# A three-layer gated graph network: the orders ahead of step 4 changed, the first tile loaded in quarters

## What was changed

On both loading queues the first tile's x comes in quarters of one graph, each with its own semaphore, for the two halves. On SP the load of adjacency 2 moves behind the transpose of tile 1, and the load of x 1 of batch 1 moves behind step 0's `turn` and the first `x_t` load. On PE step 1's hidden product waits for adjacency 1, no longer 2. On ACT `wgi_hi(0)` moves ahead of the norms of tile 1, and one norm of tile 3 moves behind `r_sigmoid(0, 1)`. On DVE `split_wgi` moves ahead of `agg_lo(0, 0)`, the zeros in `fold_ps` are made behind `reset(0, 0)`, and cast 2 compares with them.

```diff
--- before.py
+++ after.py
@@ -150,7 +150,8 @@
         first_T_ready = [sem(f"first_T_ready{j}") for j in range(TILES)]
         nat_ready = [sem(f"nat_ready{j}") for j in range(TILES)]
         adj_ready = [sem(f"adj_ready{j}") for j in range(TILES)]
-        head_x = [[sem(f"head_x{j}{part}") for part in range(2)] for j in range(2)]
+
+        head_x = [[sem(f"head_x{j}{q}") for q in range(QUAD)] for j in range(2)]
         whh_loaded, wih_loaded, next_loaded = sem("whh_loaded"), sem("wih_loaded"), sem("next_loaded")
         out_stored = [sem(f"out_stored{j}") for j in range(TILES)]
         turns_begun, casts_begun = sem("turns_begun"), sem("casts_begun")
@@ -292,8 +293,9 @@
                 if new := due(XT_LOAD_AT, kind, b, t, ahead=0):
                     load_xt(*new)
 
-            for j in range(2):
-                sp.dma_start(x_nat[:, j, 0:TILE // 2], x_dram[0, j][:, 0:TILE // 2]).then_inc(head_x[j][0], 16)
+            for q in (0, 2):
+                sp.dma_start(x_nat[:, 0, q * P:(q + 1) * P], x_dram[0, 0][:, q * P:(q + 1) * P]).then_inc(head_x[0][q], 16)
+            sp.dma_start(x_nat[:, 1, half(0)], x_dram[0, 1][:, half(0)]).then_inc(head_x[1][0], 16)
             sp.dma_start(w_raw[:, 0:WHH_AT], packed[:, 0:WHH_AT]).then_inc(wih_loaded, 16)
             load_adj(0, 0)
             sp.dma_start(w_raw[:, W_NEXT_AT:PACKED], packed[:, W_NEXT_AT:PACKED]).then_inc(next_loaded, 16)
@@ -302,17 +304,19 @@
             sp.wait_ge(head_lo, parts_to(0))
             turn_into_hT(0)
             load_x(0, 3)
-            load_adj(0, 2)
             sp.wait_ge(head_lo, parts_to(1))
             turn_into_hT(1)
+            load_adj(0, 2)
             load_adj(0, 3)
             sp.wait_ge(head_lo, parts_to(2))
             turn_into_hT(2)
             load_x(1, 0)
             sp.wait_ge(head_lo, parts_to(3))
             turn_into_hT(3)
+            for t in range(2):
+                slot(HEAD, 0, t)
             load_x(1, 1)
-            for t in range(FIRST):
+            for t in range(2, FIRST):
                 slot(HEAD, 0, t)
             with sp.Fori(0, batches - 3) as b:
                 for t in range(FIRST, FIRST + STEPS):
@@ -363,7 +367,7 @@
                 wait(pe, h_ready, steps_to(b, t - 2))
                 if kind == HEAD and t == 1:
 
-                    pe.wait_ge(adj_ready[2], 1)
+                    pe.wait_ge(adj_ready[1], 1)
                 if final(kind, t):
                     for part in range(2):
                         product(half_n(part), whh, hT[:, l, j, :, half(part)], 2)
@@ -569,8 +573,9 @@
                 nc.scalar.activation(w_fold[:, l - 1, :], folded(l), ACT.Copy,
                                      scale=WSCALE).then_inc(fold_copied, 1)
 
-            for j in range(2):
-                act.dma_start(x_nat[:, j, TILE // 2:TILE], x_dram[0, j][:, TILE // 2:TILE]).then_inc(head_x[j][1], 16)
+            for q in (1, 3):
+                act.dma_start(x_nat[:, 0, q * P:(q + 1) * P], x_dram[0, 0][:, q * P:(q + 1) * P]).then_inc(head_x[0][q], 16)
+            act.dma_start(x_nat[:, 1, half(1)], x_dram[0, 1][:, half(1)]).then_inc(head_x[1][2], 16)
             act.dma_start(w_raw[:, WHH_AT:W_NEXT_AT], packed[:, WHH_AT:W_NEXT_AT]).then_inc(whh_loaded, 16)
             act.dma_start(x_nat[:, 2, :], x_dram[0, 2]).then_inc(x_loaded[2], 16)
             act.wait_ge(const_made, 3)
@@ -578,11 +583,11 @@
             head_relu()
             head_first_tile()
             whh_hi()
+            wgi_hi(0)
             for q in range(QUAD):
                 head_norm(1, q)
             agg_hi(0, 0)
             head_first_hi(1)
-            wgi_hi(0)
             copy_folded(1)
             copy_folded(2)
             act.wait_ge(fold_copied, 2)
@@ -596,10 +601,11 @@
             agg_hi(0, 1)
             z_sigmoid(0, 0)
             tanh(0, 0)
-            for q in range(QUAD - 1):
-                head_norm(3, q)
+            head_norm(3, 0)
+            head_norm(3, 1)
             r_sigmoid(0, 1)
-            head_norm(3, QUAD - 1)
+            head_norm(3, 2)
+            head_norm(3, 3)
             head_first_hi(3)
             agg_hi(0, 2)
             z_sigmoid(0, 1)
@@ -647,10 +653,13 @@
 
             def head_cast(j):
 
-                dve.wait_ge(head_zero, 1)
+                if j < 2:
+                    dve.wait_ge(head_zero, 1)
+                else:
+                    dve.wait_ge(zero_made, 1)
                 dve.wait_ge(adj_loaded[j], 16)
                 nc.vector.tensor_tensor(adj16[:, j, :, :].rearrange("p q t -> p (q t)"), adj_raw[:, j, :],
-                                        n_ps[:, 1, :], ALU.not_equal).then_inc(adj_ready[j], 1)
+                                        n_ps[:, 1, :] if j < 2 else fold_ps[:, :], ALU.not_equal).then_inc(adj_ready[j], 1)
 
             def cast_adj(b, j):
 
@@ -740,8 +749,8 @@
                 if j >= 2:
                     dve.wait_ge(x_loaded[j], 16)
                 for q in range(QUAD):
-                    if j < 2 and q % 2 == 0:
-                        dve.wait_ge(head_x[j][q // 2], 16)
+                    if j == 0 or (j == 1 and q % 2 == 0):
+                        dve.wait_ge(head_x[j][q], 16)
                     done = nc.vector.bn_stats(stats[:, j % 2, q, :], x_nat[:, j, q * P:(q + 1) * P])
                 done.then_inc(stats_made, 1)
 
@@ -789,15 +798,17 @@
                                     ALU.mult).then_inc(bias_ready, 1)
             head_stats(2)
             head_moments(2)
+            split_wgi()
             agg_lo(0, 0)
             head_first_lo(1)
-            split_wgi()
             head_cast(1)
             head_stats(3)
             head_moments(3)
             dve.wait_ge(bias_ready, 2)
             dve.wait_ge(head_hidden, 1)
             reset(0, 0)
+            dve.wait_ge(wlo_ready, 2)
+            nc.vector.memset(fold_ps[:, :], 0.0).then_inc(zero_made, 1)
             head_first_lo(2)
             agg_lo(0, 1)
             head_cast(2)
@@ -807,11 +818,7 @@
             agg_lo(0, 2)
             slot(HEAD, 0, 2)
             slot(HEAD, 0, 3)
-            dve.wait_ge(wlo_ready, 2)
-            nc.vector.memset(fold_ps[:, :], 0.0).then_inc(zero_made, 1)
-            slot(HEAD, 0, 4)
-            slot(HEAD, 0, 5)
-            for t in range(TILES + 2, FIRST):
+            for t in range(TILES, FIRST):
                 slot(HEAD, 0, t)
             with dve.Fori(0, batches - 3) as b:
                 for t in range(FIRST, FIRST + STEPS):
```

## The program it belongs to

```python
A = (adj != 0).astype(x.dtype)
h = jnp.maximum(_layernorm(x, axis=-1), 0.0)
for i in range(3):
    m = h @ weight[i]
    aggr = jnp.einsum('bst,bsd->btd', A, m)
    gi = aggr @ w_ih.T + b_ih          # split into i_r, i_z, i_n
    gh = h @ w_hh.T + b_hh             # split into h_r, h_z, h_n
    r = sigmoid(i_r + h_r); z = sigmoid(i_z + h_z)
    n = tanh(i_n + r * h_n)
    h = (1 - z) * n + z * h
out = x + h
```

## Baseline

| | |
|---|---|
| median of 3 executions | 434.97 us (434.52 to 436.55) |
| the profiled execution | 434.77 us |
| its span, first to last instruction | 432.9 us |
| instructions | 8306, of them PE 2530 matmuls and 2530 weight loads |
| busy PE, weight load, DVE, ACT, POOL | 424.8, 215.6, 329.8, 343.7, 344.1 us |
| DMA | 59.59 MB in 120693 packets |

### One profiled run, no edit

The page is one execution under the profiler, slowest core; times in us unless marked ns, Lnnn a source line. Parts: engine busy times, 40 slices in busy tenths (PEclk is TensorE's granted clock), DMA queues, the critical chain, the costliest instruction groups (busy, mean ns, idle before and its releaser), DMA issues.

```text
span 432.9 us, 8306 instructions
## 1 busy us (share of the span) xinstructions
PE 424.8 (98%) x2530; PEld 215.6 (50%) x2530; DVE 329.8 (76%) x706; ACT 343.7 (79%) x621; POOL 344.1 (79%) x373
## 2 busy tenths in 40 slices
PE   7999999999999999999999999999999999999996
PEld 3445454545454545454545454545454545454543
DVE  6878898778777778777878777878787778676665
ACT  6878987888788877888878887788877888766764
POOL 3888798778987799868998689886899778976465
PEclk9999999999999999999999999999999999999999
DMA  6598463884448943486526864368542874344432
GB/s 202 145 193 218 102 140 83 195 210 105 121 91 205 181 104 102 123 206 158 119 96 137 229 128 105 105 161 213 111 120 73 195 207 82 99 95 102 95 76 73
DMA packets 120693, 59.59 MB, mean 138 GB/s; under 512 B 103520, under 2 KB 104544, under 8 KB 120672
## 3 DMA queue, kind: packets, MB, share of 16 engines
q1 hardware_dynamic: 119952, 58.48, 56.2%
q10 hardware_dynamic: 720, 0.86, 0.6%
HBM read 25.76 MB, written 8.39 MB: 79 GB/s over the span
## 4 chain that ended last, share of the span: by engine, by line
PE 92%; ACT 2%; DVE 2%; DMA 2%; POOL 1%; issue 1%; DVEq 0%; SPq 0%; ACTq 0%; POOLq 0%
PE agg_ps L347 10%; PE n_ps L331 9%; PE r_ps L333 9%; PE r_ps L332 9%; PE r_ps L331 9%; PE n_ps L333 9%; PE n_ps L332 9%; PE z_ps L333 9%; PE z_ps L332 9%; PE z_ps L331 9%; DMA nat<-hT 1%; DMA x_nat<-in_x 1%; ACT r_buf L504 0%; ACT normed_ps L452 0%; DVE stats L745 0%
## 5 line engine op out<-in xcount | busy, mean ns | idle before, releaser
L885 POOL TENSOR_TENSOR p_buf<-z_buf,h 128x512 f32<-128x512 f32 x96 | 121.1, 1262 | 5.8 <-ACT z_buf L509 4.7
L701 DVE SCALAR_TENSOR_TENSOR n_ps<-z_buf,n_ps 128x512 f32<-128x512 f32 x95 | 66.1, 696 | 74.3 <-ACT n_ps L514 74.0
L866 POOL TENSOR_TENSOR hT<-h,hT 128x512 f16<-128x512 f32 x64 | 74.1, 1158 | 59.4 <-ACT hT L520 58.6
L514 ACT ACTIVATE n_ps<-n_ps,w_raw 128x512 f32<-128x512 f32 x95 | 63.0, 664 | 43.8 <-PE n_ps L333 43.8
L504 ACT ACTIVATE r_buf<-r_ps,bias_rz 128x512 f32<-128x512 f32 x96 | 66.1, 688 | 25.0 <-PE r_ps L333 22.1
L665 DVE TENSOR_TENSOR aggT<-agg_ps,aggT 128x512 f16<-128x512 f32 x96 | 65.9, 687 | 16.1 <-ACT aggT L500 16.0
L714 DVE SCALAR_TENSOR_TENSOR n_ps<-n_ps,bias_hn,r_buf 128x512 f32<-128x512 f32 x95 | 71.7, 754 | 1.3 <-ACT r_buf L504 1.2
L709 DVE TENSOR_TENSOR h<-p_buf,n_ps 128x512 f32<-128x512 f32 x94 | 64.5, 686 | 4.1 <-POOL p_buf L885 0.9
L509 ACT ACTIVATE z_buf<-z_ps,bias_rz 128x512 f32<-128x512 f32 x95 | 65.1, 685 | 1.6
L347 PEld LDWEIGHTS agg_ps<-adj,nat 128*128 128x128 f16 x768 | 50.8, 98 | 25.2 <-DVE adj L652 2.0
L500 ACT ACTIVATE aggT<-agg_ps 128x512 f16<-128x512 f32 x96 | 56.4, 587 | 7.5 <-PE agg_ps L347 6.8
(11 more groups left out here) (117 smaller groups left out, 814.0 us busy)
## 6 DMA issues: line engine op xcount, KB each, us to landing
adj_raw<-in_adj SPq DMA_DIRECT2D x32, 256.0 KB, 3.1
x_out<-in_x_t SPq DMA_DIRECT2D x32, 256.0 KB, 2.9
out<-x_out SPq DMA_DIRECT2D x31, 256.0 KB, 2.2
x_nat<-in_x SPq DMA_DIRECT2D x29, 256.0 KB, 2.9
nat<-hT SPq DMA_TRANSPOSE x64, 3.1
hT<-nat SPq DMA_TRANSPOSE x32, 3.1
x_nat<-in_x ACTq DMA_DIRECT2D x2, 128.0 KB, 3.0
x_nat<-in_x SPq DMA_DIRECT2D x2, 128.0 KB, 2.7
```

Source lines behind the costliest of these rows:

```text
L701: nc.vector.scalar_tensor_tensor(n_ps[:, p, :], z_buf[:, p, :], 1.0, n_ps[:, p, :], ALU.subtract, ALU.mult).then_inc(q_ready, 1)
L866: nc.gpsimd.tensor_tensor(hT[:, l + 1, j, 1, :], h32[:, l + 1, j, :], hT[:, l + 1, j, 0, :], ALU.subtract).then_inc(lo_ready, 1)
L885: made = nc.gpsimd.tensor_tensor(p_buf[:, p, cols], z_buf[:, p, cols], h32[:, l, j, cols], ALU.mult)
```

## Forecast, written ahead of the run

TensorE is fully busy from step 4's start at 28.58 us, so only the head counts. 0.46 (holes closed) + 0.3 (quarters) = 0.76 us, giving a median of 434.2 us, range 433.1 to 435.2.

## On the chip

New time over old: 0.9972, so close to no change.

The changed kernel takes 433.76 us (median of 11 executions, 433.34 to 434.44), the kernel before 434.97 us (434.52 to 436.55, 11 executions): ratio 0.9972, 95% interval 0.9964 to 0.9981, 1.2 us faster. The profiled execution has a span of 432.2 us for 432.9. In it step 4 begins at 27.81 us for 28.58, and that difference of 0.77 us is the whole difference of the two spans (432.94 and 432.17).

A forecast was written before the change was run, and what follows sets the result against it.

The forecast's parts named there:

- PE bound from step 4 on, so only its start counts: From 28.58 us TensorE is always busy, so the end moves only as the start of step 4's aggregation does.
- the first rival: Ahead of step 4, the fetch misses the state transpose, which lands at 26.9: gain 1.43 us, time 433.5; chance 0.30.
- The two holes close and 0.46 us is kept: PE's head holes of 0.37 and 0.60 us close; 0.46 us is kept, 0.51 goes to a new hole.
- The reset of step 1 is held by POOL's product: On VectorE the reset follows step 0's new state, which waits for POOL's product until 18.40: reset at 19.05 for 19.51.
- Memset and moved loads cost and give nothing: Memset fits VectorE's idle 0.50 us before 15.34, costing at most 0.1; two SP loads behind transposes hold nothing on the path.
- Quarters: 0.3 us: Quarter loads of the first tile's x start the head's chain 0.3 us earlier, moving everything behind it.
- the 0.5 us that the prediction worked out from that fit: Alternative gain for the quarters: last quarter there at 3.34, first statistic at 2.9; set aside for the trace's rows.
- The loads issued 0.45 us later hold no engine: In the head, weights, adjacencies and x 2 are issued 0.45 us later; no engine waited for weight or adjacency transfers themselves.
- The state transpose takes 4.4 us because of a fetch: Ahead of step 4, an instruction fetch on the same DMA engines, between 26.0 and 26.5, delays the landing from 3.1 us.
- The prediction's reading that only fetches explain late landings: The two late transposes, of 4.4 and 5.0 us, each had a fetch; 33 without one had a median of 3.1.
- The fetch is tied to TensorE's place in its program and moves with it, so step 4 gains what PE gains: Fetch moves 0.46 us with PE, transpose 0.3; they still collide, landing at 28.05, so step 4 gains 0.46 us.

The follow-up runs named there:

- the swap: Changed kernel with VectorE's reset of step 1 moved between the two halves of step 0's new state: 433.14 us, ratio 0.9959 to the kernel before.
- loads_back: Changed kernel with adjacency 2 and x 1 of batch 1 loaded at their old places on SP: 433.87 us, ratio 0.9975 to the kernel before.
- before_short_warm: Kernel before, with TensorE's first twelve 512-column warming matmuls as 48 of 128 columns: 434.15 us, ratio 0.9986 to the kernel before.

## Looking back

### Why the prediction was right, and where a step of it missed

- *PE bound from step 4 on, so only its start counts.* Right: 0.77 us at that start, and as much in the span. The forecast was 0.76, and 434.2 for 433.76. That 0.76 and 0.77 agree so closely is luck. The forecast took its 0.76 from PE, which came 0.94 us earlier (26.75 for 27.69) and then waited longer. What set the start was the transpose: it was issued 0.77 us earlier, where about 0.6 was forecast, and took 4.4 us again. The medians differ by 1.2 us; the forecast is just under the interval's lower end (0.8 us), and the measured median lies nearer to the first rival's 433.5 than to 434.2. The fetch's place differs between executions, which is where I look for the rest, but the runs don't show how often it does in the kernel before.
- *The two holes close and 0.46 us is kept.* The holes closed; 0.65 us was kept of what isn't the quarters' (20.33 - 19.38 - 0.3), with a new hole of 0.39 for 0.51. The term of 0.46 was too small: I priced the split's move on PE alone, and VectorE's order gained too. From tile 2's statistics to tile 3's moments it needed 4.46 us before and 4.32 after, and POOL's product, which releases the reset, followed 0.14 us earlier.
- *The reset of step 1 is held by POOL's product.* Right, 17.96 and 18.57; the swap took it away and the hole with it.
- *Memset and moved loads cost and give nothing.* Right for the memset (14.58, in the idle stretch) and, by loads_back, for the loads as long as the fetch falls on the state transpose.
- *Quarters: 0.3 us.* Right in size at the end of the statistics (4.01 for 4.30): the four quarters took 2.0 to 2.5 us to land, the two halves 2.7 and 2.9. Behind that point it is not safe: in two of the executions seen, adjacency 0 came later than VectorE wanted it, and 0.2 to 0.3 us was lost again. By the fit of the Trainium skill, DMA: Bandwidth & Descriptors, section "Anatomy of one DMA — SWDGE (gpsimd) path", a 64 KB transfer would take 2.15 us, an estimate; the trace's 2.0 to 2.5 us lies around it. The gain was not the 0.5 us that the prediction worked out from that fit, because the third quarter landed at 3.50, and VectorE waited 0.27 us for it.
- *The loads issued 0.45 us later hold no engine.* Wrong. PE waited 0.65 us for weights at 6.84, and 1.3 and 1.5 in other executions; that wait ends ahead of the first aggregation, which the adjacency's cast releases. VectorE waited 0.15 and 0.20 us for adjacency 0 in two executions, and that moved the head. How much of it is the later issue stays open: in before_short_warm, with every load at its old time, the weights landed at 7.00 and adjacency 0 at 8.30, as late as in those.
- *The state transpose takes 4.4 us because of a fetch.* Right, and shown by moving the fetch in both kernels. The prediction's reading that only fetches explain late landings was too strong: the next state transpose of the changed kernel took 4.5 us without one, for a reason that was not looked for.
- *The fetch is tied to TensorE's place in its program and moves with it, so step 4 gains what PE gains.* This step failed in its precision. It happened to hold for the profiled execution (26.1 to 25.3), but the fetch was at 22.6 in another of the same kernel, and at 20.0 where PE ran only 0.4 us earlier. That it is TensorE's fetch fits: with 36 matmuls and 36 weight loads more in TensorE's program alone it came at 16.2 to 18.1 in six profiles, and never before 20.0 in the eight others. Counted in the traces, TensorE had started 225 to 227 matmuls and weight loads at the fetch in five of those eight, 171 to 187 in the other three, and 187 to 207 in the six with short warming. So the place in the program holds to some 50 instructions, which here is up to 6 us, and not to the 0.5 us that the forecast needed. What sets it off within that was not found.

### What to carry to other kernels

Before a hole is counted as gain, look for the next wait behind it on every engine that feeds it: here 0.97 us of closed holes gave 0.65, and part of that by an order on VectorE that no hole on PE shows. When the first load is made earlier, look at the loads behind it: the next one to be awaited can take the gain back. A transfer that lands late once, among dozens that don't, should be held against the instruction queues in the same window before its neighbours in the queue are moved. Where fetches fall on different transfers from one execution to the next, one profile is one draw: compare landings in two, and let the medians decide what a change is worth.

### What was not expected of the hardware

One 16 KB instruction fetch in the head takes 1.0 to 1.4 us on a DMA engine, and a transpose issued 0.9 to 2.2 us ahead of it lands in 3.7 to 4.8 us for 3.1 (eleven profiles). Splitting TensorE's first twelve warming matmuls into 48 of the same columns in all moved the head's fetch from 20 to 26 us (eight profiles) to 16 to 18 us (six profiles). It gave 0.76 us in the kernel before and 0.64 in the changed one, beside 1.2 us for the whole change.
